# A gate product moved from VectorE to GpSimd, and one ScalarE copy moved to the end of its step

**Trace summary.** How to read it: one execution, slowest core, us unless ns; L and a number is a source line. 1 busy time by engine, 2 the same in 40 slices (tenths; PEclk the granted TensorE clock), 3 DMA queues, 4 the chain that set the end, 5 groups by cost and what they waited for, 6 DMA issues and landing times.

```text
span 783.0 us, 15517 instructions; the slowest of 8 cores (772.9 to 783.0 us)
## 1 busy us (share of the span) xinstructions
PE 704.8 (90%) x4223; PEld 581.1 (74%) x4223; DVE 574.1 (73%) x859; ACT 478.3 (61%) x1069; POOL 244.7 (31%) x355
## 2 busy tenths in 40 slices
PE   2588999999979999999987999999999999999981
PEld 2577898888768888888866889988885666666650
DVE  5868999998156666666741448788788999999942
ACT  2455677666526666666664787788776656565540
POOL 1000100100013344344440345566671323233232
PEclk9898999999979999999998998889889888888896
DMA  8991333332446566566421111111110577777868
GB/s 205 230 245 54 109 95 96 97 94 82 134 121 197 169 190 185 172 187 187 149 82 44 52 55 55 42 55 56 54 55 1 69 98 95 104 99 95 104 81 108
DMA packets 73762, 86.09 MB, mean 110 GB/s; under 512 B 6344, under 2 KB 40912, under 8 KB 73680
## 3 DMA queue, kind: packets, MB, share of 16 engines
q1 hardware_dynamic: 59936, 60.20, 25.4%
q0 software_dynamic: 13744, 24.91, 21.3%
HBM read 43.41 MB, written 41.68 MB: 109 GB/s over the span
## 4 chain that ended last, share of the span: by engine, by line
PE 72%; issue 9%; ACT 8%; DVE 7%; DMA 2%; POOL 1%; ACTq 0%; DVEq 0%; POOLq 0%
PE bank L816 7%; PE bank L622 4%; PE bank L664 4%; PE bank L799 4%; PE bank L784 4%; PE bank L806 4%; PE bank L699 4%; PE bank L666 4%; PE bank L624 4%; PE bank L686 4%; PE bank L623 4%; PE bank L693 3%; PE bank L849 3%; PE bank L883 3%; PE bank L838 3%
## 5 line engine op out<-in xcount | busy, mean ns | idle before, releaser
L1417 DVE SCALAR_TENSOR_TENSOR ring<-plane_a,taps,ring 128x1024 f32<-128x1024 f32 x112 | 145.1, 1301 | 5.6 <-DVE ring L1417 0.5
L1196 DVE SCALAR_TENSOR_TENSOR ring<-plane_a,taps,ring 128x1024 f32<-128x1024 f32 x105 | 132.7, 1277 | 6.2 <-PE bank L666 4.0
L622 PE MATMUL bank<-ring_r,weights_high 128*128 128x512 f32 x160 | 85.3, 533 | 15.2 <-ACT ring L989 12.5
L1497 POOL TENSOR_TENSOR ring_r<-ring,ring_r 128x512 fp32r<-128x512 f32 x31 | 39.8, 1284 | 146.3 <-ACT ring_r L983 146.3
L1397 DVE TENSOR_TENSOR ring<-ring,bank 128x260 f32<-128x260 f32 x128 | 46.1, 419 | 51.9 <-ACT ring L1039 51.3
L816 PE MATMUL bank<-ring,squares 128*128 128x260 f32 x256 | 68.9, 417 | 0.4 <-DVE ring L1397 0.4
L1489 POOL DMA_DIRECT2D ring_r<-in_patches x32 | 17.0, 536 | 162.8 <-PE bank L666 162.8
L1546 POOL DMA_DIRECT2D out<-ring x31 | 26.8, 864 | 124.1 <-DVE ring L1470 98.6
L624 PE MATMUL bank<-ring_r,weights_high 128*128 128x512 f32 x160 | 64.3, 402 | 0.0
L623 PE MATMUL bank<-ring_r,weights_low 128*128 128x512 f32 x160 | 63.9, 399 | 0.0
L664 PE MATMUL bank<-ring,plane_a 128*128 128x128 f32 x256 | 59.4, 316 | 0.0
(11 more groups left out here) (168 smaller groups left out, 1825.5 us busy)
## 6 DMA issues: line engine op xcount, KB each, us to landing
out<-ring POOLq DMA_DIRECT2D x63, 256.0 KB, 5.5
ring_r<-in_patches POOLq DMA_DIRECT2D x32, 256.0 KB, 3.1
q_scratch<-ring SPq DMA_DIRECT2D x32, 256.0 KB, 2.0
ring<-q_scratch SPq DMA_DIRECT2D x32, 256.0 KB, 2.8
ring<-in_x SPq DMA_DIRECT2D x32, 256.0 KB, 3.3
out<-ring SPq DMA_DIRECT2D x32, 256.0 KB, 2.1
v_scratch<-ring SPq DMA_DIRECT2D x32, 256.0 KB, 2.0
plane_a<-v_scratch SPq DMA_DIRECT2D x32, 256.0 KB, 3.1
```

Source lines behind the costliest of these rows:

```text
L622: mm(out, left[0], right[1], start=True, stop=False)
L1196: v.scalar_tensor_tensor(out=eight(parts(n)), in0=tap_rows(n, own[m]), scalar=taps0[:, own[m]:own[m] + 1], in1=eight(parts(n) if m else se ...
L1417: v.scalar_tensor_tensor(out=eight(convs_v(n)), in0=tap_rows(n, own[m]), scalar=taps1[:, own[m]:own[m] + 1], in1=eight(convs_v(n)), op0=AL ...
```

**Starting point.**

- Median of 3 runs: 779.35 us (777.83 to 850.69)
- Profiled execution: 784.84 us, slowest core's span 783.0 us
- Spans of the cores: 772.9 to 783.0 us
- Granted TensorE clock, cores 0 to 3, 4 to 7 (median): 0.936, 0.962
- TensorE (PE) busy: 704.8 us, 90%
- VectorE (DVE) busy: 574.1 us, 73%
- ScalarE (ACT) busy: 478.3 us, 61%
- GpSimd (POOL) busy: 244.7 us, 31%
- TensorE, 660 to 700 us (last stage): busy 40.00 of 40.00 us, granted clock 0.87
- Longest piece of the chain that ended last, behind 730 us: 7.75 us, a DMA into `out`, from 767.45 us

**Task.**

```python
    qkv = conv1x1(W_qkv, x)
    q_s, k_s, v_s = jnp.split(qkv, 3, axis=1)
    v_s_conv = lax.conv_general_dilated(v_s, W_dw, ...)           # 3x3, depthwise
    attn = jax.nn.softmax(jnp.einsum('bhcn,bhdn->bhcd', q, k) * scale_s, axis=-1)
    out_s = conv1x1(W_proj_s, out_s + v_s_conv)
    xf = jnp.fft.rfft2(x, norm='ortho')
    spatial_weights = conv1x1(W_ff2, jax.nn.gelu(conv1x1(W_ff1, x), approximate=False))
    freq_weights = jnp.fft.rfft2(spatial_weights, norm='ortho')
    out_f = jnp.fft.irfft2(xf * freq_weights, s=(h, w), norm='ortho')
    out_f = conv1x1(W_proj_f, out_f)
    gate_f = jax.nn.sigmoid(conv1x1(W_gsf, out_s) + b_gsf[:, None, None])
    gate_s = jax.nn.sigmoid(conv1x1(W_gfs, out_f) + b_gfs[:, None, None])
    return x + out_s * gate_s + out_f * gate_f
```

**Patch.** In the second stage ScalarE's copy of s (`keep_s`), which stood fourth in its step, ahead of the gelu and of the rounding of x1, stands last. In the last stage the product of `out_s` and its gate leaves VectorE; GpSimd does it, in program order between the store of the gated f of this step and the store of the gated s of the step before. All waits and buffers stay.

```diff
-            skewed([(5, copy_v), (1, copy_out), (3, copy_x1_t), (5, before_last(keep_s)), (4, make_gelu), (2, round_x1)])
+            skewed([(5, copy_v), (1, copy_out), (3, copy_x1_t), (4, make_gelu), (2, round_x1), (5, before_last(keep_s))])
...
-            def gate_out_s(t):
-
-                done(dve, gate_s_done, t)
-                done(dve, out_s_done, t)
-                moved(dve, s_added, t, 4)
-                v.tensor_tensor(flat(gated_s(t)), flat(out_s(t)), flat(gate_s(t)), ALU.mult).then_inc(s_gated, 1)
-
-            skewed([(0, cut_outf), (2, gate_out_f), (2, gate_out_s), (0, taps_beside_gates)])
+            skewed([(0, cut_outf), (2, gate_out_f), (0, taps_beside_gates)])
...
+            def gate_out_s(t):
+
+                done(pool, gate_s_done, t)
+                done(pool, out_s_done, t)
+                moved(pool, s_added, t, 4)
+                g.tensor_tensor(flat(gated_s(t)), flat(out_s(t)), flat(gate_s(t)), ALU.mult).then_inc(s_gated, 1)
+
...
-            skewed([(0, before_last(add_f)), (1, add_s)])
+            skewed([(0, before_last(add_f)), (0, gate_out_s), (1, add_s)])
```

**Predicted.** It took TensorE to pace the second stage and, busy throughout 660 to 700 us, to bound most of the last. Sum: 779.35 - 11 - 4 + 1 = 765, rounded up to 766 us for clock; range 756 to 777 us.

**Outcome.** Slower: a run takes 2.8% more time than it did.

| | before | after |
|---|---|---|
| Median | 779.35 us (3 runs), 784.91 us with a fourth beside the kernel after | 801.31 us (801.22 to 802.71, 4 runs) |
| Ratio after to before | | 1.0276, 95% interval 1.0229 to 1.0323 |
| Spans of the cores, profiled execution | 772.9 to 783.0 us | 792.8 to 799.6 us |
| Second stage, first to last read-out matmul (L722), over the cores | 172.0 to 172.5 us | 174.2 to 176.5 us |
| Last stage, first to last inverse-column matmul (L883), over the cores | 165.1 to 168.4 us | 183.6 to 187.3 us |

The kernel is 2.8% slower, where 1.7% faster was forecast. In some executions the cores of a die showed a lower granted clock and took longer; the medians here are over all runs, the ratios leave those executions out, and where too few are left for a ratio, their times are given one by one and the stages of the trace are compared.

What follows compares the result with a forecast made beforehand.

Steps and rivals of the forecast that it cites:

- a product of 1.3 us a step: Last stage: GpSimd gains about 1.3 us a step for the moved product and has room beside its two issues.
- the 0.68 us that it saved: Last stage: VectorE loses 0.68 us of work a step when the product of out_s and its gate leaves it.
- gelu and rounding run while TensorE is on its Gram and s matmuls: Second stage: with the copy of s last, only two copies stand between s and the projection; Gram and s matmuls 0.48 + 0.91 us.
- 11 were to be gained: Second stage: less idle time (about 0.36 us) and refill before the projection in some 30 steps, 11 to 16 us, counted as 11.
- 4 us of gain: Last stage: VectorE's relief counts only where taps hold back the next projection and up to 747.6 us; 4 us faster.
- The 1 us of extra time: End of the kernel: GpSimd's slower multiply delays issues, 1 us slower.
- the closing wait for the accumulating store: End of the kernel: the wait of 7.75 us for an accumulating store was claimed to stay.
- The way named for a slower time: GpSimd's multiply between accumulating stores frees buffers 0.7 us late in 32 steps: about 802 us; slower by over 2% 0.04.
- a denser TensorE: Second stage: with less idle time TensorE may lose some clock, so the gain was counted as 11 us of 11 to 16.

**Why the prediction was wrong.**

**The main cause: two engines can't read this way at once.** The forecast gave GpSimd a product of 1.3 us a step because GpSimd had idle time, and let VectorE keep the 0.68 us that it saved. The step that failed is what the product does to VectorE: the forecast put it at nothing, without a reason. Both operands of the product lie in SBUF, and so do both tensor operands of VectorE's taps. A tap that meets the product stands until the product is over: 2.60 us instead of 1.28 in the trace. In the last stage that happened to 26 of the 77 taps on every core, 35 us in all, so VectorE, which the move was to relieve by 0.68 us a step (22 us), lost about 1.1 us a step on top. With GpSimd's product cut to 8 of 512 columns the kernel took 761.8 us; with 512 columns 796.1 us (the second stage as before in both); with GpSimd writing for 1.9 us a step and reading nothing 762.6 us. What is left for the reads of the full 512 columns is 34 us. The last stage from its first to its last inverse-column matmul took 165 to 168 us before, 148.7 without the conflict, 184 to 187 with it. In the median of the cores that is a relief of 17 us and a loss of 38 us, net 21.

The Trainium skill states this on its page "SBUF — State Buffer", section "Who interferes with whom": a VectorE instruction with two SBUF inputs contends with a GpSimd instruction that reads SBUF, and not with one that only writes it, and the shared ports are an exclusive lock. The runs here agree in both halves: taps of 2.60 us beside the reading product, of 1286 ns in the mean beside the writes. The same section says that issue order decides who blocks. The recorded starts here don't show such an order: the product of 512 columns held taps that began up to 0.20 us before it, while the product of 8 columns waited for taps that began 0.12 us behind it.

The conflict could have been read in the trace of the kernel before. In the third stage a GpSimd sum of two SBUF operands (128x252) took 1.73 us where a tap had just begun and 0.72 us where none ran.

**Second stage: a wait was overlooked.** The step that failed is "gelu and rounding run while TensorE is on its Gram and s matmuls". The gelu can. The rounding of x1 can't: its output buffer is freed by the v matmuls of the same step, the last work of TensorE's step before the next read-out. In the old order it ran so late that this wait never showed in the profile. In the new order it reached its turn early, waited there 1.1 us a step (22.4 us over 20 steps), and held the copy of s and the copy of v behind it. TensorE's wait before the projection went from 0.36 to 0.47 us a step and the stage from 172.4 to 175.6 us: 3 us lost where 11 were to be gained. With the copy of s between gelu and rounding the stage took 163.6 us and TensorE was busy 119.84 of 120 us. The forecast was right that the projection waits for ScalarE's queue, and its 11 us were near the 8.7 us that this other order gains in the stage; the order that was changed to was not the one that collects it.

**Last stage: the limiter was misread.** The forecast took TensorE, busy 40.00 of 40.00 us at a granted clock of 0.87, for the pacer, and wrote off most of VectorE's relief (4 us of gain). VectorE was busy 38.75 us of the same 40, and it set the pace. This could have been read before: on the core with the clock of 0.87 the stage took 165.5 us, on another core, at the full clock of 1.00 up to 720 us, 167.1 us, with TensorE busy 37.25 of 40 us. A stage that takes the same time at either clock isn't paced by TensorE. With VectorE relieved and the conflict absent, the stage took 148.7 us: the relief was worth 17 us, four times the term of the sum.

**The end of the kernel.** From the start of the last inverse-column matmul to the end it was 19.4 to 21.0 us over the eight cores before, and 19.7 to 20.3 us after. The 1 us of extra time that was forecast for a slower multiply there isn't seen; the closing wait for the accumulating store, which was to stay at 7.75 us, was 5.99 us on the slowest core.

**The way named for a slower time** gave about 802 us, close to the 801.3 measured, by luck, since its mechanism was another. It had GpSimd's product delay the stores and the buffers. Those waits exist, 11 us of ScalarE's idle time, but with GpSimd writing instead of reading they were 18.5 us and the kernel ran in 762.6 us. They lie off the path.

**In sum:** forecast -11 us (second stage), -4 (last stage), +1 (end). In the median of the eight cores it was +3, then -17 for the relief and +38 for the conflict, and nothing at the end, which makes +24, as the median of the cores' spans grew, from 774.5 to 798.3 us. The slowest core, which is what is timed, grew by 22 us, from 779.35 to 801.31 us.

**What to carry to other kernels.**

Before work moves from VectorE to an idle GpSimd, look at the operands on both sides: where GpSimd's instruction reads SBUF and its neighbours on VectorE read two SBUF operands, as here, GpSimd's time is added to VectorE's and its idle time is no room. Look in the trace for instructions of the same kind that take much longer beside the other engine's. To find the pacer of a stage, compare the stage's length on cores with different granted clocks, not one core's busy share. When an operation moves in an in-order queue, list the waits of all that it now stands behind, those too that show no idle time in the profile, since the old order may have hidden them.

**What the runs showed of the hardware.**

The conflict is exclusive. A tap caught by GpSimd's product of 512 columns took 2.60 us (1.28 + 1.32); the group view's mean of 1670 ns hides that most taps stayed at 1283 ns (the median). A GpSimd product of 8 columns took 1.43 us in the median beside taps of 1.28 us, and about 0.5 us without them. Which of the two engines waited doesn't follow from their recorded starts. VectorE's product with one operand in PSUM wasn't held up in the one step of each core in which it began under GpSimd's product: 691 ns on the slowest core, against 681 ns in the median.

GpSimd's settings of a tile, which only write, lengthened none of the 66 taps that ran beside them (1272 to 1286 ns).

TensorE kept the full granted clock (1.00) in the second stage, 240 to 360 us, with 119.84 of 120 us busy, in the one execution traced with the copy of s behind the gelu, so a denser TensorE cost no clock there, though the forecast allowed for some.
